# Causal mask of the attention scores: added by VectorE instead of by mask matmuls

### What is the reference?

```python
q, k, v = (proj(Wq), proj(Wk), proj(Wv))          # (batch, 16 heads, tokens, 16)
q = _apply_rope(q, cos, sin)
k = _apply_rope(k, cos, sin)
scores = jnp.einsum('bhqd,bhkd->bhqk', q, k) * scale
causal = jnp.tril(jnp.ones((Sv, Sv), dtype=bool))
scores = jnp.where(causal[None, None], scores, -jnp.inf)
attn = jax.nn.softmax(scores, axis=-1)
out = jnp.einsum('bhqk,bhkd->bhqd', attn, v)
out = out.transpose(0, 2, 1, 3).reshape(Bv, Sv, D_MODEL)
return jnp.einsum('bsd,ed->bse', out, Wo)
```

### What was edited?

The product of mask and identity is left out of `score`, which now closes its accumulation with the score matmuls. VectorE waits for each pair's scores and adds the mask (now 128x128 in fp32, transposed, in SBUF) to the two diagonal blocks of the pair in PSUM, 128x256 in one instruction. ScalarE waits for that addition in diagonal steps. On VectorE the additions of step s + 1 stand ahead of the copies and side items of step s.

```diff
@@ score (TensorE)
                     last = quarters(pe, s_tile[p][:, j, off:QC], k_rows[:, hg % 2, h, kb * P:(kb + 1) * P],
-                                    q_rows[:, hg % 2, h, qc * QC + off:(qc + 1) * QC], True, kb < KQ * qc)
-                    if kb >= KQ * qc:
-
-                        last = quarters(pe, s_tile[p][:, j, off:off + P], mask[:], identb[:], False, True)
+                                    q_rows[:, hg % 2, h, qc * QC + off:(qc + 1) * QC], True, True)
                 last.then_inc(scored[p], 1)
@@ exps (ScalarE)
             for p in range(2):
-                act.wait_ge(scored[p], b * STEPS + s + 1)
+                if kb >= KQ * qc:
+                    act.wait_ge(masked[p], b * NDIAG + DIAGONAL.index(s) + 1)
+                else:
+                    act.wait_ge(scored[p], b * STEPS + s + 1)
@@ vector (VectorE)
+        def hide_later_keys(b, s):
+
+            hg, qc, kb = SLOT_OF[s]
+            if kb < KQ * qc:
+                return
+            off = (kb - KQ * qc) * P
+            for p in range(2):
+                dve.wait_ge(scored[p], b * STEPS + s + 1)
+                block = s_tile[p][:, :, off:off + P]
+                dve.tensor_tensor(block, block, row_bcast(mask[:], 2, [P, 2, P]), ALU.add).then_inc(masked[p], 1)
+
@@ iteration (VectorE)
+            if b is not None:
+                hide_later_keys(b, 0)
             for s in range(STEPS + 1):
+                if b is not None and s + 1 < STEPS:
+                    hide_later_keys(b, s + 1)
                 if b is not None and s in COPY_AT:
                     copy_sums(b, COPY_AT[s])
                 if p is not None:
```

More of the change, by code:

```diff
@@ L718 @@
 HGSTEPS = STEPS // NHG
+DIAGONAL = [_s for _s, (_hg, _qc, _kb) in enumerate(SLOT_OF) if _kb >= KQ * _qc]
+NDIAG = len(DIAGONAL)
 COPY_AT = {min(e + 1, TAIL): n for n, e in enumerate(SLOT_END)}
@@ L876, in sequence_programs @@
     cos, sin = m.sb("cos", [P, S]), m.sb("sin", [P, S])
-    identb, mask = m.sb("identb", [P, P], BF16), m.sb("mask", [P, P], BF16)
+    mask = m.sb("mask", [P, P])
     q_rows, k_rows = m.sb("q_rows", [n_rows, 2, HG, S], BF16), m.sb("k_rows", [n_rows, 2, HG, S], BF16)
@@ L940, in sequence_programs @@
     scaled = m.sem("scaled")
+    masked = [m.sem(f"masked{p}") for p in range(2)]
     in_range_ready, range_summed = m.sem("in_range_ready"), m.sem("range_summed")
@@ L1345, in iteration @@
                             check_range(q)
-        pool.memset(identb[:], 0.0)
         pool.memset(mask[:], 0.0)
@@ L1352, in gpsimd @@
         pool.drain()
-        pool.affine_select(out=identb[:], in_=identb[:], compare_op=ALU.not_equal, fill=1.0,
-                           base=0, pattern=[[-1, P]], channel_multiplier=1)
         pool.affine_select(out=mask[:], in_=mask[:], compare_op=ALU.is_ge, fill=MASKED,
-                           base=0, pattern=[[-1, P]], channel_multiplier=1)
+                           base=0, pattern=[[1, P]], channel_multiplier=-1)
         pool.drain()
```

### What did one profiled run look like?

How to read it: one execution, slowest core, us unless ns; L and a number is a source line. 1 busy time by engine, 2 the same in 40 slices (tenths; PEclk the granted TensorE clock), 3 DMA queues, 4 the chain that set the end, 5 groups by cost and what they waited for, 6 DMA issues and landing times.

```text
span 3316.9 us, 112957 instructions
## 1 busy us (share of the span) xinstructions
PE 2886.1 (87%) x46420; PEld 1543.6 (47%) x46420; DVE 1439.1 (43%) x5208; ACT 1593.5 (48%) x2211; POOL 957.2 (29%) x721
## 2 busy tenths in 40 slices
PE   7999989369898989898989989898989898989874
PEld 5556656224354444444444545354535353545442
DVE  4666666323353444343434434343535353525222
ACT  2332332026555555555555555555656555556550
POOL 3344343131333223231313232323231323223200
PEclk9999999689999999999999999999999999999996
DMA  2112211122323242323333242424242424232320
GB/s 81 61 53 63 63 51 51 60 82 58 101 70 105 70 106 70 95 76 90 86 80 101 65 113 57 116 53 115 62 114 58 114 54 111 60 105 64 101 61 16
DMA packets 189490, 258.00 MB, mean 78 GB/s; under 512 B 20160, under 2 KB 166720, under 8 KB 179776
## 3 DMA queue, kind: packets, MB, share of 16 engines
q1 hardware_dynamic: 188992, 250.72, 28.9%
HBM read 156.27 MB, written 84.93 MB: 73 GB/s over the span
## 4 chain that ended last, share of the span: by engine, by line
issue 25%; PE 24%; POOL 10%; DMA 8%; ACT 5%; DVE 5%; SPq 3%; DVEq 1%; POOLq 0%; ACTq 0%
PE s_post_bank L177 8%; PE s_s_tile L177 6%; PE s_prep_bank L177 5%; PE s_o_bank L1199 4%; DMA s_x<-x_mix 4%; POOL s_rest L1323 2%; ACT s_probs L1271 2%; POOL s_x L1309 2%; DMA s_den<-s_odd_num 2%; POOL s_part L1328 2%; POOL s_turned_qk L1317 1%; POOL s_turned_qk L1318 1%; SPq L1039 1%; SPq L1007 1%; DMA s_recip_rows<-recip 1%
## 5 line engine op out<-in xcount | busy, mean ns | idle before, releaser
L1271 ACT ACTIVATE s_probs<-s_s_tile 128x1024 f32<-128x1024 f32 (+3 forms) x1536 | 1161.8, 811 | 879.1 <-PE s_s_tile L177 867.1
L177 PE MATMUL s_s_tile<-s_q_rows,s_k_rows 96*32 96x512 bf16 (+3 forms) x12288 | 797.9, 337 | 147.3 <-issue 79.0
L1199 PE MATMUL s_o_bank<-s_probs,s_v 128*32 128x512 f32 (+3 forms) x6144 | 644.3, 494 | 3.9 <-ACT s_probs L1271 3.9
L177 PEld LDWEIGHTS s_s_tile<-s_q_rows,s_k_rows 96*32 96x32 bf16 x12288 | 316.9, 97 | 546.8 <-ACT s_probs L1271 291.6
L177 PE MATMUL s_s_tile<-s_identb,s_mask 128*32 128x128 bf16 x8192 | 427.6, 224 | 1.1 <-issue 1.0
L388 ACT ACTIVATE t_silu<-t_psG,t_b_ig 128x512 f32<-128x512 f32 x128 | 88.0, 687 | 376.4 <-PE t_psG L319 376.4
L177 PE MATMUL s_prep_bank<-s_prep_xnT,s_w_qk 128*32 128x512 f32 x2048 | 248.4, 605 | 21.8 <-DVE s_rope L1463 21.0
L177 PEld LDWEIGHTS s_s_tile<-s_identb,s_mask 128*32 128x32 bf16 x8192 | 233.9, 99 | 45.4 <-issue 28.1
L346 PE MATMUL t_psY<-t_w_so,t_silu 128*128 128x256 f32 x1024 | 237.7, 392 | 0.0
L319 PE MATMUL t_psG<-t_xnT,t_w_ig 128*128 128x512 f32 x512 | 227.3, 597 | 0.8 <-ACT t_xnT L379 0.8
L193 POOL TENSOR_TENSOR s_prep_var_eps<-s_prep_moments,c_eps 128x4 f32<-128x4 f32 x64 | 14.8, 231 | 736.1 <-DVE s_prep_moments L187 736.1
(11 more groups left out here) (160 smaller groups left out, 3792.7 us busy)
## 6 DMA issues: line engine op xcount, KB each, us to landing
parts<-s_part SPq DMA_DIRECT2D x192, 256.0 KB, 2.2
s_q_rows<-parts SPq DMA_DIRECT2D x96, 256.0 KB, 4.9
s_q_rows<-parts SPq DMA_DIRECT2D x160, 128.0 KB, 3.1
s_k_rows<-parts SPq DMA_DIRECT2D x48, 384.0 KB, 6.6
t_x<-x SPq DMA_DIRECT2D x32, 512.0 KB, 4.3
x_mix<-t_x_out SPq DMA_DIRECT2D x32, 512.0 KB, 3.2
s_x<-x_mix SPq DMA_DIRECT2D x16, 1024.0 KB, 7.7
s_recip_rows<-recip SPq DMA_DIRECT2D x64, 256.0 KB
```

The costliest lines, as they stand in the source:

```text
L177: last = pe.matmul(out[cols], weights[:, cols], moving, start=start, stop=stop, skip_group_check=True)
L1199: last = pe.matmul(o_bank[n % 2][32 * h:32 * h + 32, off:QC], v[:, col:col + 32], probs[:, s % 2, h, off:QC], start=(kb == 0), stop=(kb >= ...
L1271: act.activation(probs[:, s % 2, 2 * p:2 * p + 2, off:QC], s_tile[p][:, :, off:QC], ACT.Exp, scale=float(HD) ** -0.5).then_inc(exped[p], 1)
```

### What were the times without the change?

| what | value |
|---|---|
| median of 3 runs | 3313.62 us (3310.06 to 3320.83) |
| profiled execution, its own time | 3318.64 us |
| its span in the trace | 3316.9 us |
| PE busy | 2886.1 us (87%) |
| PEld (weight loads) busy | 1543.6 us (47%) |
| ACT busy | 1593.5 us (48%) |
| DVE busy | 1439.1 us (43%) |
| POOL busy | 957.2 us (29%) |
| mean granted TensorE clock | 0.948 |
| exponentials | 732.6 to 3217.4 us |
| idle of DVE ahead of the `stats` of the preparation | 221.5 us, 216.0 of it until the load of `x` |

### Faster or slower?

The edit cost 6.2% of the run time.

The changed kernel took 3517.97 us (median; 3509.99 to 3527.13) against 3313.12 us before: a ratio of 1.0615, 95% interval 1.0582 to 1.0649, 205 us slower. The profiled execution has a span of 3520.1 us.

The account below looks back on a forecast made before the run. TensorE was taken to set the pace in steps with side items and to wait for exponentials elsewhere. 3314 + 75 (start) + 15 (elsewhere) - 16 x 5 (matmuls) + 16 x 5 (additions) gave about 3400, stated as 3390 us, between 3300 and 3470.

Parts of the forecast that it names:

- mask matmuls gone: TensorE, attention stage: 8192 mask matmuls go, at most 120 us; perhaps two thirds gained, 5 us a sequence.
- additions of steps 2 and 3, start of a sequence: Sequence start: additions stand behind statistics waiting for x and a normalization; TensorE falls back 5 us, 75 us over 15 sequences.
- additions behind long side items elsewhere: VectorE, away from the start: additions waiting behind normalizations and bank copies may cost another 1 us a sequence.
- the other 21 additions: Between scores and exponential, where TensorE already waits: 0.6 to 0.7 us in some seven diagonal steps, about 5 us a sequence.

### Why was the prediction wrong?

The direction was right, slower, and the size wrong: 3390 us was predicted within 3300 to 3470 us, and 3518 us was measured. Per sequence (mean of 13, in the profiles), between the first exponentials of steps 0 and 47 of its 48 steps, the runs give the terms in this way; 32 of the steps, the diagonal ones, have a mask:

| term, us a sequence | predicted | measured | from |
|---|---|---|---|
| mask matmuls gone | -5 | -3.4 | no mask at all against the kernel before |
| additions of steps 2 and 3, start of a sequence | +5 | +5.2 | matmuls back there: 5.0, and 0.2 for the matmuls |
| additions behind long side items elsewhere | +1 | +6.4 | matmuls back in nine more steps: 5.4, and 1.0 for the matmuls |
| the other 21 additions | +5 | +4.2 | 147.8 with matmuls in eleven steps, 142.4 with no mask; less 1.2 for the matmuls of the eleven |
| sum | +6 | +12.4 | 158.2 - 145.8 |

The terms hold in the order in which matmuls were put back, and they don't simply add up: additions in eleven steps alone (2, 3, 12, 14, 24, 25, 26, 32, 36, 45, 46) cost 17.4 us over the kernel before, where the table gives 10.4 (5.2 + 6.4 - 1.2); 5.4 us of the difference lie in steps 0 to 4. Each term also holds what the clock took.

- **The main cause.** VectorE runs in order, and the additions of some steps stand behind side items of up to 5 us, so that the exponential and then TensorE wait. With mask matmuls back in those eleven of the 32 diagonal steps the kernel took 3326.0 us with 21 steps of additions left, and 2.0 of the 12.4 us a sequence remained; with additions in those eleven alone it took 3525.9 us, as much as with all. (Both kernels also lack a pause of TensorE at twelve starts, which is worth some 30 us and has another cause.) The Trainium skill, TensorE: Matmul & The Clock Gate, section "Architectural detail: the array is 16× 32×32, not 1× 128×128", calls the queues of ScalarE and VectorE strict FIFO; by that rule the addition of step 32 could not pass the weighing of step 30, and the trace agrees: scores written by 1849.4 us got their addition at 1853.62.
- **The step that failed** is the term that priced additions "that wait behind normalizations and bank copies elsewhere" at another 1 us a sequence. It measured 6.4 us, at steps 12, 14, 24 to 26, 32, 36, 45 and 46, which makes 16 x 5.4 = 86 us of the 128 us missed. With additions in the eleven steps alone, steps 4 to 47, which hold these nine, took 7.2 us more than before. The same reading that was made for the start of a sequence had to be made for every diagonal step: add up what VectorE runs between the side bank's filling and the addition, and set it against TensorE's remaining work in the step. At step 32 that was 5 us of side items against 2.75 us of weighing and projection (1849.22 to 1851.97 us in the trace after).
- **The gain was mis-sized.** Two thirds of the 120 us were thought to be gained, 80 us; the kernel without any mask is 60 us faster than the kernel before. TensorE's weight loads then wait more for exponentials (297.8 us against 245.3 between 1000 and 3200 us), which takes back part of the gain. That is 20 to 26 us of the miss.
- **The start was right in size and wrong in mechanism.** The prediction had VectorE sit until the load of x landed, 13.87 us in the kernel before. In the changed kernel it waited 0.84 us for x at one start (32.5 us in the whole run against 216.0), as it spends that time on the scores and additions of steps 0 and 1; statistics, moments and a normalization between the additions make the 5.2 us. Where only eleven steps had additions, the wait for x was real, 12.71 us, and steps 0 to 4 took 17.7 us instead of 12.3.
- **The additions in the chain** of the other steps cost 4.2 us a sequence where 5 were predicted. Their length is the small part: with every addition of the 32 steps cut from 426 to 170 ns, the kernel won 40 us of 205.
- **Not counted** was the interval from step 47 to the next 0, 13.7 us before and 15.0 us after, some 18 us in all. It was 13.5 to 15.0 us in the five kernels in which TensorE pauses a second time in the first scores, and 10.5 to 11.8 us in the three in which it doesn't; what makes the pause, and what moved the interval from 13.7 to 15.0 us, is open.
- **One step earlier was not enough.** With the eleven additions one step earlier in VectorE's program the kernel took 3515.6 us: the delay moved from step 32 to step 33 and from 14 to 15. Steps 0 to 4 got 2.5 us shorter, and steps 35 to 40 got 2.5 us longer. What would undo it is a shorter stretch of side items between two additions; that was not tried.
- **The clock followed.** The mean granted clock fell from 0.948 to 0.920, from 345 to 563 us at 1.2 GHz instead of 2.4 (the missing share over 0.5, times the span). Before, the low stretches of a sequence lie between its predecessor's step 47 and its own step 8; after, they are longer there and stand also around steps 14 to 17 and 32 to 34, behind the delays of steps 14 and 32, after TensorE had waited (3.19 us at one step 32, with 0.67 granted over the 3 us that followed). With matmuls back in the eleven steps the mean was 0.946 again, so the fall goes with the late additions. What it cost can only be estimated: TensorE was busy in 189 us of the low stretches before and in 371 us after, and work takes nearly twice as long there (16 score products 1.90 us at a granted clock of 0.50, 1.04 us at 1.00), so up to some 90 of the 205 us were paid in this way. The prediction had no term for it, and no run holds the clock and keeps the waits, so the share isn't shown.

### What carries over to other kernels?

Work taken off the busiest engine and put into the hand-over between two engines costs what the receiving in-order engine has ahead of it, not its own length: here 0.43 us of work waited for 4.2 us at step 32, and TensorE's clock fell behind such waits. Ahead of such a move, list for every step what the receiving engine runs between the moment its input is ready and the moved instruction, and compare it with the slack of the step; a mean busy share of 43% of the receiving engine says nothing of that. Spread long side items of that engine over steps without hand-overs first (not tried here), or keep the costly steps on the old engine; that took 3326.0 us here, still 0.5% slower than the kernel before, so no placing that was run made the move pay.

### What did the runs show that was not expected?

VectorE's product of two SBUF operands and a GpSimd addition don't run together. Before, VectorE was first (1809.93, 1.22 us) and GpSimd's `s_part` took 3.00 us instead of 2.15; after, GpSimd was first and VectorE's product took 2.88 us. Over 1000 to 3200 us before and 1000 to 3400 us after, 28 such products each, the mean went from 1.22 to 2.04 us. GpSimd, then VectorE, in the changed kernel:

```profile
1900.80 2.13 POOL L1332 TENSOR_TENSOR s_part<-s_rest,s_part 128x1024 bf16<-128x1024 f32 x1 [1.25 <-ACT s_part L1263]
...
1901.14 2.88 DVE L1514 TENSOR_TENSOR s_attn<-s_num,s_recip_rows 128x1024 f32<-128x1024 f32 x1
1903.94 0.75 DVE L1485 TENSOR_TENSOR s_s_tile<-s_s_tile,s_mask 128x256 f32<-128x256 f32 x2
```

The Trainium skill, SBUF — State Buffer, section "SBUF: two separate sides", describes the port pair of the two engines as an exclusive lock held for the whole instruction by whichever starts first. The trace agrees: the later one ends late by about the overlap, and two masks stand behind the 2.88 us.

TensorE pauses for 2.6 to 6.5 us at the start of a sequence, and in five of the eight kernels for 2.2 to 3.1 us again within the first scores, with nothing in the trace that released it ("issue"). Both come at twelve of the sixteen starts alone: those between two passes of the program's loop over the sequences. At the starts that are written out, outside the loop, the interval from step 47 to the next step 0 is 6.3 to 7.1 us; inside it is 9.4 to 17.0 us. So the pauses go with the loop's way back to its top, though no run took the loop out to show it. The second pause is missing in the three kernels that hold both mask matmuls and additions; why was not found out. It is worth about 30 us here and blurs comparisons of that size.
